# Attention over three batches at once, and expert tiles with the weights as stationary operand

**Trace summary.** The page is one execution under the profiler, slowest core; times in us unless marked ns, Lnnn a source line. Parts: engine busy times, 40 slices in busy tenths (PEclk is TensorE's granted clock), DMA queues, the critical chain, the costliest instruction groups (busy, mean ns, idle before and its releaser), DMA issues.

```text
span 814.7 us, 10244 instructions
## 1 busy us (share of the span) xinstructions
PE 594.5 (73%) x2666; PEld 393.2 (48%) x2666; DVE 407.5 (50%) x1238; ACT 161.8 (20%) x396; POOL 177.2 (22%) x264
## 2 busy tenths in 40 slices
PE   0259587796978879687874968998898888888600
PEld 0118346372744637365462446666555565565400
DVE  6161255856567585666654503333333333333288
ACT  0004113130321313032121112222222221122100
POOL 1050001405032140503214400000043316041240
PEclk9999669597786959679595989999999999999955
DMA  2478605535254553524405258998999999999820
GB/s 94 78 262 282 110 1 98 203 65 172 91 107 169 97 203 64 170 91 93 172 14 193 83 222 267 292 282 277 287 324 320 300 291 326 306 303 304 302 72 33
DMA packets 69471, 151.13 MB, mean 186 GB/s; under 512 B 9393, under 2 KB 43826, under 8 KB 68154
## 3 DMA queue, kind: packets, MB, share of 16 engines
q1 hardware_dynamic: 52786, 98.87, 42.8%
q0 software_dynamic: 15504, 50.87, 16.7%
q10 hardware_dynamic: 1152, 1.05, 0.4%
HBM read 92.53 MB, written 58.23 MB: 185 GB/s over the span
## 4 chain that ended last, share of the span: by engine, by line
PE 34%; DMA 29%; DVE 18%; issue 7%; SPq 6%; ACT 3%; POOL 3%; DVEq 0%; POOLq 0%
DMA YG<-mrows_d 12%; DMA XR<-tok_rows 12%; PE ps L970 10%; PE pt L985 6%; DVE mx L579 6%; PE ps L813 5%; DVE acc L776 4%; PE pav L847 3%; DMA parts_d<-parts 3%; SPq L277 3%; ACT XT L464 3%; PE pj L963 2%; PE pt L832 2%; PE pt L834 2%; DMA ffn_rows<-zeros 1%
## 5 line engine op out<-in xcount | busy, mean ns | idle before, releaser
L970 PE MATMUL ps<-W,XT 128*128 128x352 f32 x356 | 129.7, 487 | 20.4 <-ACT XT L464 19.9
L847 PE MATMUL pav<-PT,YG 128*128 128x256 f32 x512 | 131.2, 405 | 0.0
L579 DVE TENSOR_REDUCE mx<-ps 128x2 f32<-128x512 f32 x128 | 82.6, 687 | 83.2 <-PE ps L813 78.2
L437 ACT ACTIVATE PT<-pt 128x512 f32<-128x512 f32 x128 | 71.2, 595 | 266.8 <-PE pt L834 266.3
L813 PE MATMUL ps<-YG 76*128 76x256 bf16 x256 | 72.3, 397 | 67.7 <-DMA YG<-mrows_d 54.5
L847 PEld LDWEIGHTS pav<-PT,YG 128*128 128x128 f32 x512 | 101.0, 207 | 14.7
L741 DVE TENSOR_TENSOR INT<-SIL,ps 128x176 f32<-128x176 f32 x89 | 30.1, 338 | 155.5 <-ACT SIL L469 155.5
L985 PE MATMUL pt<-W,INTT 88*128 88x256 f32 x352 | 90.5, 378 | 0.0
L970 PEld LDWEIGHTS ps<-W,XT 128*128 128x128 f32 x356 | 60.8, 190 | 60.9 <-ACT XT L464 39.2
L832 PE MATMUL pt<-YG 76*128 76x256 bf16 x256 | 71.7, 308 | 14.9 <-DVE mt L603 14.9
L985 PEld LDWEIGHTS pt<-W,INTT 88*128 88x128 f32 x352 | 66.7, 190 | 23.5
(11 more groups left out here) (165 smaller groups left out, 560.4 us busy)
## 6 DMA issues: line engine op xcount, KB each, us to landing
W<-wexp_dram SPq DMA_DIRECT2D x92, 608.0 KB, 5.3
tok_rows<-zeros POOLq DMA_DIRECT2D x33, 512.0 KB, 7.5
ffn_rows<-zeros POOLq DMA_DIRECT2D x32, 512.0 KB, 4.8
XR<-tok_rows SPq DMA_DIRECT2D x92, 128.0 KB, 4.9
ffn_rows<-YR SPq DMA_DIRECT2D x88, 128.0 KB, 4.7
YG<-parts_d SPq DMA_DIRECT2D x72, 64.0 KB
YG<-parts_d SPq DMA_DIRECT2D x24, 192.0 KB
parts_d<-parts SPq DMA_DIRECT2D x8, 384.0 KB, 2.7
```

The costliest lines, as they stand in the source:

```text
L437: nc.scalar.activation(PT[:, hp % 2, s, :, :], pt[:, n % 2, :].rearrange("p (h t) -> p h t", h=2), ACT.Exp).then_inc(S["probs_ready"], 1)
L579: v.tensor_reduce(mx[:, tt, 2 * u:2 * u + 2], ps[:, n % 2, :].rearrange("p (h s) -> p h s", h=2), AX.X, ALU.max).then_inc(S["s_used"], 1)
L847: last = mm(pav[:, half * T:(half + 1) * T], Vz[:, s, head, :], PT[:, hp % 2, s, a, :], start=(head % HH == 0 and s == 0), stop=(head % HH ...
L970: last = mm(ps[:, n % 2, 0:2 * I], XT[:, n % 2, k, :], W[:, n % NBUF, k * 2 * I:(k + 1) * 2 * I], start=(k == 0), stop=(k == KF - 1))
```

**Old kernel.**

| What | Value |
|---|---|
| Median of 3 runs | 814.88 us (813.22 to 816.07) |
| The profiled execution | 816.59 us, its span 814.7 us |
| PE busy | 594.5 us (73%) |
| DVE busy | 407.5 us (50%) |
| ACT busy | 161.8 us (20%) |
| `attend` matmuls (L847) | 131.2 us |
| score matmuls L813, L832, L834 | 72.3, 71.7, 72.2 us |
| `gate_up` (L970), `down` (L985) | 129.7, 90.5 us |
| Chain that ended last | PE 34%, DMA 29%, DVE 18%, issue 7% |
| XR load, issue to landing (min, median, max) | 2.1, 4.9, 7.6 us |

**Reference program.**

```python
q = jnp.einsum('oc,bct->bot', Wq, target) + bq[None, :, None]   # target = layernorm(x)
k = jnp.einsum('oc,bcs->bos', Wk, source) + bk[None, :, None]
v = jnp.einsum('oc,bcs->bos', Wv, source) + bv[None, :, None]
...
dot = jnp.einsum('bhdt,bhds->bhts', q, k) / math.sqrt(HEAD_DIM)
mask = target_mask[:, :, :, None] * source_mask[:, :, None, :]
dot = mask * dot - (1.0 - mask) * NEG
amap = jax.nn.softmax(dot, axis=-1) * mask
out = jnp.einsum('bhts,bhds->bhdt', amap, v)
...
scores = jax.nn.sigmoid(logits)          # 64 experts, bias, best 4 of 8 groups, best 8 experts
g = xf @ Wg.T                            # for each expert: 176 x 256
u = xf @ Wu.T
inter = jax.nn.silu(g) * u
out = inter @ Wd.T
return (y + out * w[:, None], None)
...
shared_out = jax.nn.silu(sg) * su @ shared_down_w.T
```

**Patch.** The attention now holds three batches (`AHEAD`). In one `period(b)` the engines do the second scores and `attend` of batch b, the first scores and maxima of batch b + 1, the projection and split of batch b + 2, and the router of batch b - 1, unit by unit in a fixed interleaving; a first round makes the scores of batch 0 alone. The negative maxima are no longer added by a matmul with `sel`: SP copies them as three more rows of the query stack (`stack_max`), against rows of -1 in the key stack. The value blocks have 32 columns in place of 128, and `attend` works on four heads in four column groups. In the tile loop the weights are the stationary operand of gate and up, so the product comes out with the inner dimension on the partitions, and `inner_t` and its copy go; the gate and up weights are laid out in blocks of 128, 128 and 112 columns, `down` takes 128 and 48 rows, and the weights of a tile come in two transfers. `rows_t` of tile i + 2 now stands ahead of `down` of tile i.

```diff
+AHEAD = 3
+UNITS_S = 16
+QUAD = 4
+QUADS = HEADS // QUAD
+CT = P // QUAD
+IR = I - P
+GU = 2 * P + P // 2 + IR
...
-WN = KF * 2 * I + 2 * T
+WG = KF * GU
+WN = WG + T
+NP = WN + T
...
-        n_stack, n_vz = 2 * HEADS * T, 2 * HEADS * P
-        stacks = shared_sb[0:ROWS, 0:n_stack].bitcast(bf16).rearrange("p (n par h t) -> p n par h t", n=2, par=2, h=HEADS)
-        Vz = shared_sb[:, n_stack:n_stack + n_vz].rearrange("p (s h c) -> p s h c", s=2, h=HEADS)
-        mall = shared_sb[0:2 * MASK_ROWS, n_stack + n_vz:n_stack + n_vz + B * T]
+        n_stack, n_vz = AHEAD * HEADS * T, AHEAD * 2 * HEADS * CT
+        stacks = shared_sb[0:MAX_ROWS, 0:n_stack].bitcast(bf16).rearrange("p (n par h t) -> p n par h t", n=2, par=AHEAD, h=HEADS)
+        Vz = shared_sb[:, n_stack:n_stack + n_vz].rearrange("p (par s h c) -> p par s h c", par=AHEAD, s=2, h=HEADS)
+        mall = x1all[0:2 * MASK_ROWS, :, :].rearrange("p b t -> p (b t)")
...
+            def stack_max(b):
+
+                sp.wait_ge(S["mt_ready"], b + 1)
+                sp.nop(nofuse=True)
+                for i in range(PARTS):
+                    row = Qst[ROWS + i:ROWS + i + 1, b % AHEAD, :, :]
+                    sp.dma_start(row, mt[i * SW:i * SW + HEADS, :]).then_inc(S["max_stacked"], 16)
...
+            for b in range(B):
+                if b + 2 < B:
+                    stack(b + 2)
+                if b + 3 < B:
+                    next_source(b + 3)
+                if b + 1 < B:
+                    stack_max(b + 1)
...
+            def load_expert(e, n):
+                sp.dma_start(W[:, n, 0:WN], wexp[bass.ds(e, 1), :, :].rearrange("a p n -> (a p) n")).then_inc(w_in[n], 16)
+                sp.dma_start(W[0:IR, n, WN:NP], wtail[bass.ds(e, 1), :, :].rearrange("a p n -> (a p) n")).then_inc(w_in[n], 16)
...
+            v.memset(Kst[64:MAX_ROWS, :, :, :], -1.0).then_inc(S["ones_ready"], 1)
...
-            def batch(b, first=False, last=False):
-                maxima(b, 0)
-                maxima(b, 1)
-                repeat_max(b)
-                split_max(b)
-                if not first:
+            def period(b):
+
+                nxt, prev, new = b + 1 < B, b >= 1, b + 2 < B
+                if nxt:
+                    maxima(b + 1, 0, 2)
+                if prev:
                     normalise_out(b - 1)
-                if not last:
-                    inputs(b + 1)
-                if not first and b is not 1:
-                    keep_slots(b - 2)
-                if not first:
+                if nxt:
+                    maxima(b + 1, 2, 3)
+                if new:
+                    inputs(b + 2)
+                if nxt:
+                    maxima(b + 1, 3, 4)
+                if prev:
                     residual(b - 1)
+                if nxt:
+                    maxima(b + 1, 4, 5)
+                if new:
+                    split_bias(b + 2)
+                if nxt:
+                    maxima(b + 1, 5, 6)
+                if prev:
                     hidden(b - 1)
-                if not last:
-                    split(b + 1)
-                if not first:
-                    choose(b - 1)
+                if nxt:
+                    maxima(b + 1, 6, 7)
+                if new:
+                    split_first(b + 2)
+                if nxt:
+                    maxima(b + 1, 7, 9)
+                if new:
+                    split_rest(b + 2)
+                if nxt:
+                    maxima(b + 1, 9, 11)
+                if prev:
+                    choose_scores(b - 1)
+                if prev:
+                    choose_tops(0, GROUPS // 2)
+                if nxt:
+                    maxima(b + 1, 11, 12)
+                if prev:
+                    choose_tops(GROUPS // 2, GROUPS)
+                if nxt:
+                    maxima(b + 1, 12, 13)
+                if prev:
+                    choose_groups()
+                if nxt:
+                    maxima(b + 1, 13, 14)
+                if prev:
+                    choose_experts(b - 1)
+                if nxt:
+                    maxima(b + 1, 14, 16)
+                    repeat_max(b + 1)
+                if prev:
+                    choose_weights()
+                if nxt:
+                    split_max(b + 1)
+                if prev:
                     slots(b - 1)
-
-            inputs(0)
-            split(0)
-            batch(0, first=True)
+                    keep_slots(b - 1)
+
+            for b in range(2):
+                inputs(b)
+                split(b)
+            maxima(0, 0, UNITS_S)
+            repeat_max(0)
+            split_max(0)
+            for b in range(B):
+                order.restart()
+                period(b)
             order.restart()
-            batch(1)
-            for b in range(2, B - 1):
-                order.restart()
-                batch(b)
-            order.restart()
-            batch(B - 1, last=True)
             normalise_out(B - 1)
...
-                v.tensor_tensor(INT[:, n % 2, :], SIL[:, n % 2, :], ps[:, n % 2, I:2 * I], ALU.mult).then_inc(S["int_ready"], 1)
-
-            def copies(i, n, turn):
-                dve.wait_ge(S["it_ready"], i + 1)
-                v.tensor_copy(INTT[:, n % 2, :, :], pav[0:IH, 0:2 * P].rearrange("p (k c) -> p k c", k=2)).then_inc(S["it_copied"], 1)
+                v.tensor_tensor(INT[:, n % 2, 0, :], SIL[:, n % 2, 0, :], gup(n)[:, 0, 1, :], ALU.mult)
+                v.tensor_tensor(INT[0:IR, n % 2, 1, :], SIL[0:IR, n % 2, 1, :], gup(n)[P // 2:P // 2 + IR, 1, 0, :],
+                                ALU.mult).then_inc(S["int_ready"], 1)
...
-            def scores(b, par, tt):
-
-                if tt == 0:
+            def scores(b, n):
+
+                if n == 0:
                     pe.wait_ge(S["stacked"], STACK * (b + 1))
-                for u in range(HH):
-                    n = HH * tt + u
-                    if n >= 2 or b is not 0:
-                        pe.wait_ge(S["s_used"], 16 * b + n - 1)
-                    for a in range(2):
-                        last = mm(ps[:, n % 2, a * T:(a + 1) * T], Qst[:, par, 2 * u + a, tt * P:(tt + 1) * P],
-                                  Kst[:, par, 2 * u + a, :], start=True, stop=True)
-                    last.then_inc(S["s_ready"], 1)
+                if n >= 2 or b:
+                    pe.wait_ge(S["s_used"], UNITS_S * b + n - 1)
+                tt, u = n // HH, n % HH
+                for a in range(2):
+                    last = mm(ps[:, n % 2, a * T:(a + 1) * T], Qst[0:ROWS, b % AHEAD, 2 * u + a, tt * P:(tt + 1) * P],
+                              Kst[0:ROWS, b % AHEAD, 2 * u + a, :], start=True, stop=True)
+                last.then_inc(S["s_ready"], 1)
 
             def transpose_max(b):
                 pe.wait_ge(S["mrep_ready"], b + 1)
-                pe.wait_ge(S["v_staged"], 2 * (b + 1))
+                pe.wait_ge(S["v_ready"], min(b + 2, B))
                 for tt in range(2):
                     last = tr(mtp[:, tt * P:(tt + 1) * P], mrep[:, tt, :, :].rearrange("p i h -> p (i h)"), ident)
                 last.then_inc(S["mtp_ready"], 1)
 
-            def scores_t(b, par, hp):
-
+            def scores_t(b, n):
+
+                if n == 0:
+                    pe.wait_ge(S["max_stacked"], 16 * PARTS * (b + 1))
+                if n >= 2 or b:
+                    pe.wait_ge(S["probs_ready"], UNITS_S * b + n - 1)
+                hp, s = n // 2, n % 2
+                for a in range(2):
+                    head = head_of(hp, a)
+                    last = mm(pt[:, n % 2, a * T:(a + 1) * T], Kst[:, b % AHEAD, head, s * P:(s + 1) * P],
+                              Qst[:, b % AHEAD, head, :], start=True, stop=True)
+                last.then_inc(S["st_ready"], 1)
+
+            def attend(b, quad):
+                pe.wait_ge(S["probs_ready"], UNITS_S * b + 4 * quad + 4)
+                if quad == 0:
+                    pe.wait_ge(S["v_ready"], b + 1)
+                    if b:
+                        pe.wait_ge(S["o_ready"], b)
+                half, sub = quad // 2, quad % 2
                 for s in range(2):
-                    n = 2 * hp + s
-                    if n >= 2 or b is not 0:
-                        pe.wait_ge(S["probs_ready"], 16 * b + n - 1)
-                    for a in range(2):
-                        head = 2 * hp + a
-                        mm(pt[:, n % 2, a * T:(a + 1) * T], Kst[:, par, head, s * P:(s + 1) * P], Qst[:, par, head, :],
-                           start=True, stop=False)
-                        last = mm(pt[:, n % 2, a * T:(a + 1) * T], sel[:, head, :], mt[:, :], start=False, stop=True)
-                    last.then_inc(S["st_ready"], 1)
-
-            def attend(b, hp):
-                pe.wait_ge(S["probs_ready"], 16 * b + 2 * hp + 2)
-                if hp == 0:
-                    pe.wait_ge(S["v_ready"], b + 1)
-                    if b is not 0:
-                        pe.wait_ge(S["o_ready"], b)
```

(196 more changed lines are left out.)

101 lines of the change are left out of this document (56 added, 45 removed).

**Effect.** New time over old: 1.0178, so slower.

The changed kernel takes 827.98 us (median of 4 runs, 823.33 to 831.48) against 814.05 us before, a ratio of 1.0178 (95% interval 1.0107 to 1.025): it became slower, by 1 to 2.5%. The profiled execution took 828.11 us, its span 826.3 us.

What follows compares the result with a forecast made beforehand. Attention was taken as bound by its chain of waits, then by VectorE; the tile loop by XR transfers, with DMA engines 94% busy. 814.9 - 44 (attention) - 9 (tile loop) = 762 us, range 732 to 800.

Steps and rivals of the forecast that it cites:

- The attention period: Attention: three batches at once hide transfers under compute, VectorE bounds a period at 40.5 us, seven periods give 46 us.
- the 47.07 of the one that was read: Attention before the change: one batch took 47.07 us on the chain of waits, taken as the period to improve on.
- TensorE had room: Attention: TensorE loses the matmuls on sel, about 9 us a batch, and so has room.
- The last batch: End of attention: the last batch, which shares its period with no other, gives about 6 us.
- The start: Start of attention: the fill of Kst and the first maxima stacked by a transfer take about 8 us back.
- The tile loop: Tile loop: 3.17 us a tile in place of 3.27, 9 us less.
- the named danger: Tile loop: the earlier XR transpose makes each tile wait for the landing, 47 us more; chance of a slower kernel 0.07.
- the unlikely side: Case for 860 us: 3.8 us a tile, and attention periods of 46 us giving nothing after the longer start; slower 0.07.
- TensorE needs only 2.5 us: Tile loop: without the transposes of INT and their copy TensorE needs some 2.5 us a tile, which hardly counts.
- The bytes saved: Tile loop: a tile still moves about 0.82 MB instead of 0.88, with the DMA engines 94% busy before.

**Why the prediction was wrong.**

The forecast was 762 us, in a range of 732 to 800, and a faster kernel; measured were 827.98 us, 1.0178 times the time before. The change gains 54.0 us in the attention's seven periods and gives back 34.8 us at the start, 26.3 us in the tile loop, and 4.5 us elsewhere. The first two of these losses are the cause of the slower kernel. At the start, batch 0's second scores stand behind batch 1's transfers, and those behind GpSimd's zero fills; in the tile loop, each load of rows (XR) has too little time to land.

**The attention period: the figure right, its reason only in part.** It was forecast at 40.5 us from VectorE's busy time, its gaps and some waits, and 46 us of gain from it. The trace shows 40.2 us a period on average (36.9 to 42.9) and 54.0 us, since the periods before took 47.9 us on average and not the 47.07 of the one that was read. The transfers do lie under the work of other batches. But VectorE was not the bound by itself: of the 41.3 us of the chain of waits from 217.3 to 258.6 us, 17.2 lie on TensorE, 15.0 on VectorE and 4.6 in the transfer of the maxima. The prediction said that TensorE had room; it ran at a granted clock of 0.62 there, for 0.76 before. That the figure came out so closely is partly luck, as the waits in it were a guess.

**The last batch: wrong, small.** It was to give 6 us; the stretch from its second scores to the tile loop took 4.1 us more. No run looks into why.

**The start: the failed step in attention.** The prediction took 8 us for it and counted only the fill of the key stack's -1 rows (Kst) and the extra transfer of maxima. It was 34.8 us, in three parts.

First, 9.2 us by which the first store comes later. The fill of Kst alone took 10.30 us on VectorE, ahead of everything; moved to GpSimd, the kernel took 817.36 us. The Trainium skill, VectorE: DVE Perf Modes, section "Zero memsets can be issued as uint32 (trn2)", states that a memset takes one cycle per element whatever the type. The trace agrees in kind: 12,288 bf16 elements took 10.30 us and 3,072 f32 elements 2.62 us, both 0.84 to 0.85 ns each.

Second, 14.1 us that were missed. SyncE issues in order, and in the new order the transfer of batch 0's maxima, without which TensorE cannot begin batch 0's second scores, stands behind the stack of batch 1. That stack meets GpSimd's zero fills, which start when the first stack has landed. The store that opens it took 14.17 us, and the maxima, ready at 74.6 us, were sent only at 88.15. With the fills held back the second scores began at 81.4 us in place of 95.48, but the kernel gained only 9 us (818.84), as the fills then met batch 2's store (12.61 us). Before, batch 0's second scores needed no transfer at all, and batch 1's stack ran behind their start.

Third, the rest, 81.4 less 60.71 less 9.2, which is some 11.5 us. In the trace with the fills held back it is not a wait for batch 1's stack. About 5 us are batch 1's projection, which now stands on TensorE ahead of batch 0's first scores, and 6.5 us are the issue and the landing of the maxima's transfer (74.9 to 81.4 us). No run takes these two away.

**The tile loop: the sign was wrong, and the named danger came.** The forecast was 3.17 us a tile, 9 us less in all; it was 3.58 us, 26.3 us more. The prediction saw that the earlier transpose of XR shortens the time in which XR may land, and put 3.8 us a tile down as the unlikely side. So the mechanism was named rightly, but the 3.17 us of the forecast priced it far too low: landing, transpose, `down`, two weight issues and the XR issue form a ring, which took 6.93 us for two tiles where it was read. Issuing XR ahead of the weights, with nothing else changed, took the kernel to 806.73 us. Second, it was held that TensorE needs only 2.5 us, so that its work hardly counts. It needs 2.81 us in the new order where nothing waits for XR. With the transpose put back behind `down` alone, the waits for XR fell from 92.1 to 6.9 us and the kernel still took 826.92 us, because TensorE's own chain then took 3.49 us a tile (3.01 in the kernel before). In it are pauses around the matmul with 48 rows, which the prediction did not have. Each shows as 0.33 us ahead of a weight load. With 128 rows there and the transpose behind `down`, a tile took 3.16 us unstalled and the kernel 803.08 us; with the 128 rows alone it took 818.86 us, and the weight load's waits for XR (480 to 765 us) grew from 47.0 to 82.6 us.

So **the main cause in the tile loop is the landing of XR in the new order, with a second cost hidden behind it**, the 48-row matmul. Moving the transpose back and giving that matmul 128 rows give 1 and 9 us singly (0.4 and 1.4% by the ratios to the kernel before), together 25 us, and the loop is back at 291.4 us, against 288.82 before and 315.12 after. The bytes saved (0.82 for 0.88 MB a tile) did not set the pace, as the DMA engines were only 85% busy (640 to 680 us). The issue of the second weight transfer adds 0.53 us to the ring; joining the two transfers again was not tried.

The Trainium skill, TensorEngine Tiling (Array Packing), section "Key Properties", states that a change of the tiling mode drains TensorE. The traces are in keeping with it, if a matmul with 48 rows is such a change, which no run shows: the pauses of 0.33 us stand where 128 and 48 rows follow each other, are gone where both matmuls take 128, and the 88-row matmuls of the kernel before show none.

**What to carry to other kernels.**

Draw the ring that frees a buffer and refills it, and count every instruction that stands on the in-order engine between the landing and the release: moving a short transpose ahead of the releasing matmul took away the slack that its own load needed. When a pipeline is made deeper, price its first round by itself, with whatever else uses the DMA queues then and with the order in which one engine issues: of a gain of nearly 8 us in each of seven periods, 34.8 us were lost ahead of the first. When one undone part gives nothing, look for a second cost behind it before dropping the theory.

**What the runs showed of the hardware.**

- A matmul with 48 rows between ones with 128 cost TensorE two pauses of 0.33 us in its weight loads, and 0.33 us of a tile's 3.49 in the end.
- In attention the granted clock fell from 0.76 to 0.62 (228 to 270 us), where TensorE was busy 28.23 us in place of 32.76. The two levels are seen in the score matmuls: the median of the second scores' matmul is 421 ns after (1.2 GHz) and 273 ns before (2.4 GHz). What the period would be at the higher level was not tried.
- A store of 384 KB took 14.17 us while GpSimd's zero fills ran, and 2.6 us with the fills held back.
- With the memset of 10.33 us on GpSimd, a VectorE cast of 128x128 beside it took 4.56 us, where it takes 0.23 us in the changed kernel. The rows of that run:

```profile
1.77 10.33 POOL L382 MEMSET YG<- 15x12288 bf16 x1
...
7.62 4.56 DVE L549 CAST upb<-cs 128x128 bf16<-128x128 f32 x1
```
